# Gate logits as one wide vector product with ACT sums, and three PSUM banks for TensorE's jobs

### Which function is being tuned?

```python
mod = silu(c) @ w_adaln + b_adaln                       # shifts, scales, gates
h = modulate(ln(x), sh_msa, sc_msa)
q, k, v = split_heads(h @ w_qkv + b_qkv)
o = softmax(q @ k.T * hd ** -0.5) @ v
x = x + g_msa * (o @ w_proj + b_proj)
xf = modulate(ln(x), sh_mlp, sc_mlp)
gate_logits = xf @ w_gate                               # 288 -> 4, float32
topk_logits, topk_idx = top_k(gate_logits, 2)
gates = softmax(topk_logits)
moe = sum over the 2 chosen experts of gates * (gelu(xf @ w1[e] + b1[e]) @ w2[e] + b2[e])
out = x + g_mlp * moe
```

### Which lines change?

The T2 transposes, their eviction, the three logits matmuls and the copy are gone. Once, at the start, DVE spreads the gate weights along a free axis, PE transposes them so that every partition holds all 4 x 288 weights in PSUM banks 0 to 3, and ACT copies them to SBUF. Each tile then takes one DVE product of 4 x 288 elements and four in-place ACT activations whose accumulator output is a logit. PE's jobs turn over banks 1, 2 and 3, and a job waits for the one three places before. The row maxima move to the free half of bank 4. The projection's product `pj` has one buffer.

```diff
-        max_t = ps[:, 1, :].bitcast(BF16)
+        max_t = ps[:, 4, 256:512].bitcast(BF16)
...
-        yT = sb("yT", [P, 2, KT, P], FP32, sa)
+        gate_w = sb("gate_w", [P, E, C], FP32, sa)
+        gated = sb("gated", [P, E, C], FP32, sa)
...
-        pj = sb("pj", [P, 2, C], FP32, sa)
+        pj = sb("pj", [P, C], FP32, sa)
...
+        gate_rep = kT[:].rearrange("p g t -> p (g t)")[:, 0:KT * E * P].rearrange(
+            "p (k e q) -> p k e q", k=KT, e=E)
...
-            if t > 0:
-                jobs.append(("T2", t - 1))
             return jobs
...
-        LAST = [("PJ", NT - 1), ("T2", NT - 1)]
+        LAST = [("PJ", NT - 1)]
...
-        BANK = {job: 2 + n % 2 for n, job in enumerate(JOBS)}
+        BANK = {job: 1 + n % 3 for n, job in enumerate(JOBS)}
...
-            def evict_y(t):
-                act.wait_ge(t2_done, upto(t + 1))
-                if t >= 2:
-                    act.wait_ge(lg_done, upto(t - 1))
-                bank = BANK["T2", t]
-                copy(yT[:, t % 2, 0:KF], ps[:, bank, 0:KF * P].rearrange("p (k t) -> p k t", t=P))
-                copy(yT[0:CR, t % 2, KF], ps[0:CR, bank, KF * P:KT * P]).then_inc(yT_ready, 1)
+            def sum_logits(t):
+                act.wait_ge(gated_ready, upto(t + 1))
+                for e in range(E):
+                    last = nc.scalar.activation(gated[:, e, :], gated[:, e, :], ACT.Copy,
+                                                accum_out=logits[:, t % TPC, e:e + 1])
+                last.then_inc(lg_ready, 1)
...
+            act.wait_ge(gw_done, 1)
+            copy(gate_w[:], ps[:, 0:E, 0:C]).then_inc(gw_ready, 1)
             for kind, n in FIRST:
                 evict[kind](n)
...
                 for kind, n in others:
                     evict[kind](n)
-            evict_y(NT - 1)
+                if t > 0:
+                    sum_logits(t - 1)
+            sum_logits(NT - 1)
...
+            dve.wait_ge(ld_small, 2 * 16)
+            V.tensor_copy(gate_rep[:, 0:KF], wg[:, 0:KF].unsqueeze(3).broadcast_to([P, KF, E, P]))
+            V.tensor_copy(gate_rep[0:CR, KF], wg[0:CR, KF].unsqueeze(2).broadcast_to([CR, E, P])).then_inc(gw_spread, 1)
...
-            def keep_logits(t):
-
-                dve.wait_ge(lg_done, upto(t + 1))
-                at = LGC + E * (t % TPC)
-                V.tensor_copy(logits[:, t % TPC, :], ps[:, PV, at:at + E]).then_inc(lg_ready, 1)
+            def gate(t):
+
+                dve.wait_ge(gw_ready, 1)
+                if t > 0:
+                    dve.wait_ge(lg_ready, upto(t))
+                dve.wait_ge(y2_ready, upto(t + 1))
+                V.tensor_tensor(gated[:], gate_w[:], y2[:, t % TPC, 0:C].unsqueeze(1).broadcast_to([P, E, C]),
+                                ALU.mult).then_inc(gated_ready, 1)
...
-                if t >= 2:
-                    keep_logits(t - 2)
...
                 if t > 0:
                     norm2(t - 1)
+                    gate(t - 1)
...
-                if len(issued) > 2:
-                    wait_read(*issued[-3])
+                if len(issued) > 3:
+                    wait_read(*issued[-4])
...
-            def transpose_y(t):
...
-            def choose_logits(t, at_period):
...
-                if t >= 2:
-                    choose_logits(t - 2, t)
...
-                if t > 0:
-                    job("T2", t - 1)
...
+            pe.wait_ge(gw_spread, 1)
+            pe.wait_ge(sT_ready, 1)
+            for e in range(E):
+                for k in range(KF):
+                    nc.tensor.transpose(ps[:, e, P * k:P * (k + 1)], gate_rep[:, k, e, :], ident[:])
+                last = nc.tensor.transpose(ps[:, e, KF * P:C], gate_rep[0:CR, KF, e, :], ident[0:CR, 0:CR])
+            last.then_inc(gw_done, 1)
+            pe.wait_ge(gw_ready, 1)
```

More of the change, by code:

```diff
@@ L239, in adaln_moe_kernel @@
             sem, ("ot_done", "ox_hi", "ox_ready", "pj_done", "pj_read", "x2_ready"))
[L240 to L244, removed]
+        var2_ready, rstd2_ready, y2_ready = map(sem, ("var2_ready", "rstd2_ready", "y2_ready"))
+        gw_spread, gw_done, gw_ready, lg_ready = map(sem, ("gw_spread", "gw_done", "gw_ready", "lg_ready"))
+        rmax_ready, rexp_ready, sel_ready, rt_done, rt_read, route_ready, items_ready = map(
+            sem, ("rmax_ready", "rexp_ready", "sel_ready", "rt_done", "rt_read", "route_ready", "items_ready"))
+        gated_ready = sem("gated_ready")
         w1hi, w1_ready, w2hi, w2_ready, t_done, xT_hi, xT_ready, next_kept = map(
@@ L296, in spare @@
             return ap[:, C:CX].rearrange("p (r n) -> p r n", n=CR)
-        PV, LGC, RTC = 0, 320, 352
+        PV, RTC = 0, 320
         def own_jobs(t):
@@ L746, in w2_hi @@
                 copy(w2s[e % 2][:, 0], w2_raw[:]).then_inc(w2hi, 1)
-            start_counts(act, h1_hi, qk_read, v_ready, ox_hi, yT_ready, exp_done, rexp_ready, gelu_done, xT_hi, w1hi, w2hi)
-            evict = {"T1": evict_x, "QK": evict_qk, "V": evict_v, "OT": evict_o, "T2": evict_y}
+            start_counts(act, h1_hi, qk_read, v_ready, ox_hi, exp_done, lg_ready, rexp_ready, gelu_done, xT_hi, w1hi, w2hi)
+            evict = {"T1": evict_x, "QK": evict_qk, "V": evict_v, "OT": evict_o}
+            act.wait_ge(gw_done, 1)
+            copy(gate_w[:], ps[:, 0:E, 0:C]).then_inc(gw_ready, 1)
             for kind, n in FIRST:
@@ L871, in _ @@
             start_counts(dve, h1_ready, red_done, add_done, o_ready, ox_ready, pj_read, x2_ready, var2_ready, y2_ready,
-                         lg_ready, rmax_ready, sel_ready, rt_read, route_ready,
+                         gated_ready,
+                         rmax_ready, sel_ready, rt_read, route_ready,
                          h_ready, xT_ready, next_kept, y_read, y_gate, y_ready, w1_ready, w2_ready)
@@ L936, in residual @@
                 dve.wait_ge(pj_done, upto(t + 1))
-                V.tensor_tensor(pj[:, t % 2, :], ps[:, BANK["PJ", t], 0:C], mods2[:, t % TPC, 0, :], ALU.mult
+                V.tensor_tensor(pj[:], ps[:, BANK["PJ", t], 0:C], mods2[:, t % TPC, 0, :], ALU.mult
                                 ).then_inc(pj_read, 1)
                 dve.wait_ge(pj_read, upto(t + 1))
-                V.tensor_tensor(x_sb[:, t, :], x_sb[:, t, :], pj[:, t % 2, :], ALU.add).then_inc(x2_ready, 1)
+                V.tensor_tensor(x_sb[:, t, :], x_sb[:, t, :], pj[:], ALU.add).then_inc(x2_ready, 1)
                 dve.wait_ge(x2_ready, upto(t + 1))
@@ L1074, in _ @@
             norm2(NT - 1)
-            keep_logits(NT - 2)
-            keep_logits(NT - 1)
+            gate(NT - 1)
             select(NP - 1)
@@ L1199, in wait_read @@
             def wait_read(kind, n):
-                pe.wait_ge({"T1": h1_ready, "QK": qk_read, "V": v_ready, "OT": ox_ready, "PJ": pj_read,
-                            "T2": yT_ready}[kind], upto(n + 1))
+                pe.wait_ge({"T1": h1_ready, "QK": qk_read, "V": v_ready, "OT": ox_ready, "PJ": pj_read}[kind],
+                           upto(n + 1))
             def transpose_x(t):
@@ L1241, in project_o @@
                              lambda r, b: wp[r, b, :]).then_inc(pj_done, 1)
-            def transpose_y(t):
[L1245 to L1249, removed]
             issued = list()
-            work = {"T1": transpose_x, "QK": project_qk, "V": project_v, "OT": transpose_o, "PJ": project_o,
-                    "T2": transpose_y}
+            work = {"T1": transpose_x, "QK": project_qk, "V": project_v, "OT": transpose_o, "PJ": project_o}
             def job(kind, n):
@@ L1258, in job @@
                 issued.append((kind, n))
-                if len(issued) > 2:
-                    wait_read(*issued[-3])
+                if len(issued) > 3:
+                    wait_read(*issued[-4])
                 work[kind](n)
-            def choose_logits(t, at_period):
-                pe.wait_ge(yT_ready, upto(t + 1))
-                pe.wait_ge(o_ready, upto(at_period))
-                if t > 0:
[L1268 to L1277, removed]
             def count_places(w):
                 pe.wait_ge(sel_ready, upto(w + 1))
-                if w < NP - 1:
-                    pe.wait_ge(o_ready, upto(select_period(w) + 1))
-                    pe.wait_ge(lg_ready, upto(select_period(w) - 1))
+                pe.wait_ge(o_ready, upto(min(select_period(w) + 1, NT)))
                 o = [ps[:, PV, RTC + E * k:RTC + E * (k + 1)] for k in range(3)]
@@ L1332, in weigh_values @@
                 pe.wait_ge(exp_done, upto(t + 1))
-                if t > 1:
-                    pe.wait_ge(lg_ready, upto(t - 1))
+                routed = len([w for w in range(NP) if select_period(w) < t])
+                if routed > 0:
+                    pe.wait_ge(rt_read, upto(routed))
                 for h in range(NH):
@@ L1380, in period @@
                     job("V", 2 * u + 1)
-                if t > 0:
-                    job("T2", t - 1)
             start_counts(pe, t1_done, qk_done, v_done, mx_done, mt_done, st_done, pv_done, ot_done, pj_done,
```

(8 more changed lines are left out.)

### What does the profiler show before the change?

How to read it: one execution, slowest core, us unless ns; L and a number is a source line. 1 busy time by engine, 2 the same in 40 slices (tenths; PEclk the granted TensorE clock), 3 DMA queues, 4 the chain that set the end, 5 groups by cost and what they waited for, 6 DMA issues and landing times.

```text
span 601.9 us, 15652 instructions
## 1 busy us (share of the span) xinstructions
PE 503.9 (84%) x5700; PEld 467.0 (78%) x5700; DVE 315.6 (52%) x834; ACT 232.9 (39%) x479; POOL 194.4 (32%) x232
## 2 busy tenths in 40 slices
PE   0937979797979797988548699998999999999991
PEld 0127968686868686877548699997999999999990
DVE  5272365555464636456564555457476555555551
ACT  1004423333334233435017464374764444444440
POOL 6045022363526251221432323123224223323331
PEclk9967879897799879985559999999999999999996
DMA  9585102915152313236346715245522222223220
GB/s 282 183 195 126 25 3 61 296 65 140 39 139 87 102 50 81 96 88 239 112 171 227 274 44 196 82 145 184 158 85 84 83 83 83 81 83 85 83 70 6
DMA packets 36468, 71.01 MB, mean 118 GB/s; under 512 B 4203, under 2 KB 24813, under 8 KB 36410
## 3 DMA queue, kind: packets, MB, share of 16 engines
q1 hardware_dynamic: 28802, 47.94, 28.7%
q0 software_dynamic: 5872, 20.06, 9.2%
q10 hardware_dynamic: 1736, 2.23, 1.2%
HBM read 49.27 MB, written 21.68 MB: 118 GB/s over the span
## 4 chain that ended last, share of the span: by engine, by line
PE 70%; DVE 10%; DMA 8%; issue 4%; POOL 3%; SPq 2%; ACT 1%; POOLq 0%; ACTq 0%; DVEq 0%
PE ps L1435 19%; PE ps L1422 19%; PE ps L1171 16%; PE ps L1338 5%; PE ps L1325 3%; DMA rows_scratch<-y,places 2%; PE ps L1275 2%; DMA w_ada_sb<-in_L_cond_b_adaln_dram 2%; PE ps L1189 2%; POOL rows_scratch L598 1%; DVE mpad L911 1%; PE ps L1196 1%; DMA rows_scratch<-pad_rows 1%; DVE qT L919 1%; DMA xr<-rows_scratch 1%
## 5 line engine op out<-in xcount | busy, mean ns | idle before, releaser
L1422 PE MATMUL ps<-xT,w1s 128*128 128x256 f32 (+1 forms) x1071 | 131.8, 284 | 8.7 <-DVE xT L1107 4.4
L1422 PEld LDWEIGHTS ps<-xT,w1s 128*128 128x128 f32 (+1 forms) x1071 | 130.0, 194 | 9.8 <-issue 5.0
L1435 PE MATMUL ps<-w2s,hs 128*128 128x288 f32 x918 | 127.6, 299 | 0.0
L1435 PEld LDWEIGHTS ps<-w2s,hs 128*128 128x128 f32 x918 | 123.6, 190 | 0.6 <-DVE hs L1122 0.3
L654 POOL DMA_INDIRECT out_dram<-y_out,item_to x34 | 40.0, 1177 | 164.4 <-DVE y_out L1141 149.5
L1122 DVE TENSOR_TENSOR hs<-h,hs 128x512 fp32r<-128x512 f32 (+1 forms) x85 | 52.5, 637 | 56.2 <-ACT hs L785 56.1
L1171 PE MATMUL ps<-h,wqk 128*128 128x256 f32 (+1 forms) x448 | 70.2, 317 | 1.5 <-DVE h L893 1.5
L1171 PEld LDWEIGHTS ps<-h,wqk 128*128 128x128 f32 (+1 forms) x448 | 64.9, 221 | 2.3 <-issue 1.9
L784 ACT ACT_TABLE_LOAD x17 | 21.8, 1283 | 109.7 <-PE ps L1422 109.7
L784 ACT ACTIVATE h<-ps 128x512 f32<-128x512 f32 (+1 forms) x85 | 47.6, 559 | 15.2 <-PE ps L1422 8.2
L648 POOL DMA_INDIRECT acc<-out_dram,next_w x34 | 41.6, 1223 | 28.3 <-issue 28.3
(11 more groups left out here) (176 smaller groups left out, 695.1 us busy)
## 6 DMA issues: line engine op xcount, KB each, us to landing
mods<-mods_scratch SPq DMA_DIRECT2D x16, 432.0 KB, 5.9
xr<-rows_scratch SPq DMA_DIRECT2D x18, 360.0 KB, 3.4
w_raw<-in_L_cond_w_dram SPq DMA_DIRECT2D x4, 1296.0 KB, 8.6
item_g<-rows_scratch SPq DMA_DIRECT2D x17, 288.0 KB, 4.2
mods<-mods_scratch SPq DMA_DIRECT2D x16, 288.0 KB, 6.9
w_raw<-in_L_cond_w_dram SPq DMA_DIRECT2D x4, 1152.0 KB
rows_scratch<-pad_rows SPq DMA_DIRECT2D x5, 648.0 KB, 7.6
x_sb<-in_x_dram SPq DMA_DIRECT2D x4, 576.0 KB, 15.4
```

The source lines that it names most:

```text
L1422: last = M(unit_slot(j), w1s[e % 2][rows, a, j, :], xT[rows, b, :], start=(k == 0), stop=(k == len(PAIRS) - 1))
L1435: last = M(ps[:, 4 + i, 0:C], hs[:, a, j, rows], w2s[e % 2][:, b, j, :], start=(j == 0 and k == 0), stop=(j == HJ - 1 and k == 2))
```

### How fast was the old version?

| what | value |
|---|---|
| time, median of 3 runs | 601.51 us (601.39 to 601.63) |
| profiled execution, own time | 603.67 us |
| its span in the trace | 601.9 us |
| mean granted PE clock | 0.886 |
| PE busy | 503.9 us (84%) |
| DVE busy | 315.6 us (52%) |
| ACT busy | 232.9 us (39%) |
| POOL busy | 194.4 us (32%) |
| 110 to 200 us: PE, DVE, ACT busy | 76.72, 48.22, 30.77 of 90 us |
| 110 to 200 us: granted PE clock | 0.87 |
| 245 to 310 us: PE, DVE, ACT busy | 48.18, 38.09, 19.77 of 65 us |
| 245 to 310 us: granted PE clock | 0.69 |
| chain that ended last | PE 70%, DVE 10%, DMA 8%, issue 4%, ACT 1% |

### What did the forecast say?

The prediction took the attention stage, 61 to 289 us, to be bound by TensorE's ordered program and the hand-overs that stop it. Its terms summed as 27 + 7 + 4 - 8 - 1 = 29 us saved: 572.5 us, range 561 to 586.

### What happened to the run time?

New time over old: 0.9605, so faster.

The kernel after takes 578.25 us (574.86 to 582.11, 4 runs) against 601.57 us (4 runs); the ratio is 0.9605, 95% interval 0.9539 to 0.9671. The forecast was 572.5 us, range 561 to 586. The profiled execution of the kernel after took 577.66 us, with a span of 575.9 us, 26.0 us under that of before; 2.4 of the 26.0 stand ahead of the first key projection: POOL's first norm, which waits for a load, began at 30.62 us in place of 32.99 in that execution. So 23.6 us are left for the change.

A forecast was written before the change was run, and what follows sets the result against it.

The forecast's parts named there:

- Work off PE: Attention stage: a transpose group and a logits product leave TensorE's program sixteen times, 1.7 us a tile, 27 us saved.
- The value projection's wait goes: Odd periods: seven waits (17.1 us) go, about 1.7 us each returns at the next key projection; net 7 us saved.
- Bank waits on the eviction of qTb: PE's bank waits on qTb, 7.0 us in total, mostly go with three banks: 4 us saved.
- The sums hold the softmax: Even periods: ACT's four sums after DVE's product may delay weighing values 0.5 to 1 us; with last two periods, 8 lost.
- The opening: Start of kernel: twelve transposes and an eviction of 1152 columns while PE waits for x; 1 us lost.
- The new router tail: End of router chain: 1.35 + 2 us replaces transposes, eviction, product and copy, about as long; worth nothing.
- The other side: Sums over 1 us each, softmax 4 us late in 16 periods, 64 us lost against 38 gained: near 628 us; slower 0.05.
- Waits and holds: Attention stage: 7 us from the projections' waits and 4 from qTb bank waits, less 8 for held softmax; 3 us gained.

### Why was the prediction right on the time, and where its terms were off?

The prediction was 572.5 us with a range of 561 to 586; 578.25 us was measured, 23.3 us gained of 29. The main cause of the gain: with the logits' work gone PE is busy 21.7 us less in the attention periods, and the third bank keeps its idle time from growing. Each half was also run alone. With the third bank alone the kernel gained 16.6 us (ratio 0.9724), with the logits off PE alone 14.6 us (0.9757), with both 23.8 us (0.9605). From the scores of the first tile to those of the last the traces show:

| kernel | length | PE busy | PE idle | granted clock |
|---|---|---|---|---|
| before | 219.8 us | 188.7 us | 31.1 us | 0.85 |
| third bank alone | 203.2 us | 180.7 us | 22.5 us | 0.89 |
| logits off PE alone | 208.7 us | 171.4 us | 37.3 us | 0.84 |
| both | 196.8 us | 167.0 us | 29.7 us | 0.86 |

The halves overlap by about 7 us: taken off on top of the third bank, the logits' work saves 13.6 us of busy time and adds 7.2 us of idle time. Half of what the third bank gains alone, 8.0 of 16.6 us, is no wait at all but the same matmuls at a higher granted clock, which was in no term of the forecast.

- **Work off PE, sixteen times 1.7 us, 27 us counted as saved: the largest miss, for its end.** PE's busy time fell by 27.2 us over the whole kernel, but by 21.7 us in the periods. Another 5.8 us went between the last scores and the first expert matmul, where they saved nothing: that stretch went from 32.3 to 33.1 us, as PE waits there for the last choice of experts, by 10.8 us. The forecast itself called the router's new end worth nothing and yet counted all sixteen tiles.
- **The value projection's wait goes and a new one of 1.7 us comes at the key projection, a net of 7 us: mis-sized.** The mechanism was as forecast: the value projection ran at once, and the key projection waited for the last piece of h1. But of the seven waits counted as the value projection's, 17.1 us, only six were its own, 15.3 us. The new wait was 2.5 us on average and up to 3.4, 15.2 us in six, and 2.3 us more stood at the output projection. The net was a loss of 2 us. A wait of 1.7 us comes out when the old wait, 2.72 us, and the removed work, 1.76 us, are taken off PE's way to the key projection (244.12 us in the trace of before), and 1.35 us are put on DVE's to the last piece of h1 (239.99 us). So PE's arrival was moved forward, but its old, slow matmuls stayed in the sum. Behind its wait the value projection had taken 2.04 us at a granted clock of 0.51; without it 1.18 us at 1.00, and the scores behind it 1.06 in place of 1.44 us. Counted from the transposes of x that stand ahead in both kernels, PE came to the wait 1.1 us earlier than this sum has it and DVE's last piece 0.4 us later; the wait was 3.4 us. The same holds in most periods: of the six value projections behind the wait five took 2.04 to 2.05 us before, and after the change one took 2.03 us and five 1.16 to 1.50.
- **Bank waits on the eviction of qTb, put at 4 us gained by the third bank: wrong in cause and size.** The 7.0 us were waits of PE's weight loads; the matmuls' own were 2.5 us in three. With the third bank alone they stayed at 2.4 us. They went with the transposes of the normed rows, which had them, and with these went 5.4 us of other waits that no term had (3.8 us for the normed rows, 1.6 us for the attention output).
- **The sums hold the softmax, put at 8 us lost in the periods and the last two: about right.** PE idled 5.4 us before the weighing of values, of which the trace names the softmax for 1.0 and nothing for 4.4, and 3.2 us at the maximum scores, against 0.5 us before. That the sums set the 4.4 us too is shown by making every sum twice: they became 13.6 us. Each sum is a 0.43 us activation with a 0.19 us read of the accumulator that runs beside the next one; four took 1.8 us, inside the 1.7 to 2.5 us forecast. The Trainium skill, page "ScalarE: Activation LUTs", section "What ACT_TABLE_LOAD costs", gives an activation with immediate scale and bias as 186 ns plus 0.833 ns an element. Worked out from that page, 288 elements are estimated at 426 ns; the shortest in the trace took 426 ns and the median 428, so it agrees.
- **The opening, where transposing the gate weights was put at 1 us lost: wrong, but small.** From POOL's first norm to the first key projection it was 9.6 us in both kernels. The stretch from there to the first scores was 1.9 us shorter, and in these traces that goes with the third bank: 16.0 us with the third bank alone, 18.2 with the logits off PE alone, 18.2 before.
- **The new router tail worth nothing: right**, within the 0.8 us lost.
- **The other side, 628 us if each sum took over 1 us: excluded by the 0.43 us a sum.** How far that side was to be feared is shown by doubling: with every sum made twice the kernel took 604.85 us (1.0032), with the product made twice 613.41 us (1.0165). The gain is gone in both, though DVE was busy 58% and ACT 44% of the span.

Waits and holds were put at 3 us gained in the sum (7 and 4 less 8), and PE's idle time fell by 1.4 us. That these are so near is luck in part: 2 us lost in place of 7 gained at the projections were made up by the 5.4 us above and by 2.6 us less for the row maxima. The forecast's 29 us are 5.7 over the measured 23.3; the work at the end that saved nothing, 5.8 us, is the one term of that size.

The doubled product cost 34 us for 22 us of DVE work. In the traces about half of the loss is PE's idle time (46.1 us against 29.7 in the periods), and the rest is PE at a lower clock: the same matmuls took 181.2 us in place of 167.0, at a mean granted clock of 0.79 in place of 0.86. The forecast had no term for what the clock costs or gives back.

Where the product stands matters as much as its length. Moved behind the low parts that PE's projections wait for, it cut the wait on h1 from 15.2 to 10.0 us but let the sums, and with them the softmax, start 2.7 us later in the odd period that was read; the kernel took 596.04 us (0.9899, 0.9789 to 1.0008). With the product and the sums over one expert in four, the attention periods took 181.95 us in place of 196.77, in one run: of the work that the change put on DVE and ACT, three quarters still cost about 15 us.

What stays open: the 6.4 us that the logits half adds to the third bank in the periods lie before tile 4 and behind tile 10, in single traces; which wait gives them is not shown. Nor is it shown why the clock differs: it mostly moved together with PE's idle time, and no run was made to part the two.

### What carries over to other kernels?

Before pricing work taken off an engine that runs in order, move its arrival at the next wait forward by that work, and by what its matmuls gain when they no longer come behind a wait at a low clock: a wait on a partner that didn't get faster grows by as much. Count the work only in the stretches where that engine ends last; here 5.8 of 27.2 us of it lay where it did not. Read which instruction each wait of a helper's line belongs to, and whether it is the matmul's or only the weight load's. When one buffer more lets a job run ahead, look at the next job that reads from the same producer; the wait most likely stands there. Work moved to a half-idle engine is free only if nothing behind it in that engine's order feeds the bottleneck; list everything behind it (here the low parts on DVE, and the softmax by way of ACT) before choosing its place.

### What did the runs show of the hardware?

Behind a wait PE's matmuls often ran at a lower granted clock, but the wait before them doesn't decide it alone. In the kernel after, six key projections of fourteen matmuls by 256 columns came behind a wait:

| wait | fourteen matmuls | granted clock in them |
|---|---|---|
| 3.40 us | 3.07 us | 0.55 |
| 3.14 us | 2.42 us | 0.73 |
| 2.96 us | 2.08 us | 0.88 |
| 2.52 us | 1.91 us | 1.00 |
| 2.04 us | 2.75 us | 0.63 |
| 1.16 us | 1.91 us | 1.00 |

A value projection took 2.03 us at 0.53 right behind other matmuls, and the next one, under 3 us later, 1.18 us at 1.00. In the kernel before four of them took 2.05 us at 0.50 (1.2 GHz, the lower of the two levels), about 1.7 times the 1.18 us at 1.00 (2.4 GHz). The Trainium skill says in "TensorE: Matmul & The Clock Gate", section "What's actually happening": "the default state is throttled, and activity releases the throttle". The row behind the wait of 3.40 us (0.55) agrees, and the one behind 2.52 us (1.00) shows no throttle.

In kernels with the same PE program the mean granted clock in the attention periods mostly fell as the idle time rose: 0.89 with 22.9 us idle, 0.86 with 29.7, 0.84 with 37.3, 0.80 with 40.7, 0.79 with 46.1. With the product moved to the end it was 0.86 at 45.8, so idle time alone doesn't set it.

The reading of ACT's accumulator is an instruction of its own in the trace, 0.19 us, yet successive sums start 0.43 us apart: it runs beside the next activation. The softmax began at 191.74 us, while the last read (191.64 to 191.83 us) still ran, so it isn't held by it either. What needs the logit is: the router's first operation began at 208.21 us, right behind the last read of that tile, which ended at 208.17.
